# Two graph layers on eight cores: a unit of adjacency tiles stored tile by tile instead of row by row

### What is the reference?

```python
h = item_feat @ W_item.T + b_item
b = x @ W_user.T + b_user
x = layernorm(x + relu(adj @ h + b))            # first layer
msg = x @ W + B
weights = where(adj < 1, exp(-(1 / adj - 1) ** 2 / 0.5), 0)
x = layernorm(x + weights @ msg)                # second layer
```

### Which lines change?

A unit of two or three tiles lies in DRAM as one dense piece per tile. Partition p's row of the unit, 8192 bytes in one piece (6696 in the last block), becomes two pieces of 4096 bytes that lie 512 KB apart (three of 2232). The place in SBUF is the same. Units of a single tile keep their layout.

```diff
         def adj_of(x):
             rows, cols = area(x)
             at = pl.offset[x]
-            return adj[at:at + rows * cols].rearrange("(p n) -> p n", p=rows)
+            return adj[at:at + rows * cols].rearrange("(t p n) -> p t n", p=rows, n=width(x))
+
+        def raw_of(x):
+            rows, cols = area(x)
+            return raw[x % RAW][0:rows, 0:cols].rearrange("p (t n) -> p t n", n=width(x))
...
-                sync.dma_start(raw[x % RAW][0:rows, 0:cols], adj_of(x)).then_inc(raw_loaded[x % RAW], 16)
+                sync.dma_start(raw_of(x), adj_of(x)).then_inc(raw_loaded[x % RAW], 16)
...
-                    pool.dma_start(weights_of(u), adj_of(pl.unit_of_own[pl.uses[u][1]])).then_inc(weights_loaded[u], 16)
+                    pool.dma_start(weights_of(u).unsqueeze(1), adj_of(pl.unit_of_own[pl.uses[u][1]])).then_inc(weights_loaded[u], 16)
...
-            unit = units[at:at + rows * count * wide].reshape(rows, count, wide)
+            unit = units[at:at + rows * count * wide].reshape(count, rows, wide)
             for i, t in enumerate(tiles):
-                unit[0:pl.TILE[t], i, :] = part[pl.TILE_AT[t]:pl.TILE_AT[t + 1]]
+                unit[i, 0:pl.TILE[t], :] = part[pl.TILE_AT[t]:pl.TILE_AT[t + 1]]
```

### What did one profiled run look like?

How to read it: one execution, slowest core, us unless ns; L and a number is a source line. 1 busy time by engine, 2 the same in 40 slices (tenths; PEclk the granted TensorE clock), 3 DMA queues, 4 the chain that set the end, 5 groups by cost and what they waited for, 6 DMA issues and landing times.

```text
span 1373.4 us, 14917 instructions; the slowest of 8 cores (1368.8 to 1373.4 us)
## 1 busy us (share of the span) xinstructions
PE 1326.8 (97%) x5920; PEld 1040.9 (76%) x5920; DVE 1144.0 (83%) x996; ACT 1074.8 (78%) x795; POOL 23.3 (2%) x49
## 2 busy tenths in 40 slices
PE   6899989999999999999999999999999999989997
PEld 5678667777877777777777787777777877778784
DVE  4778789888888898788988898889888888889875
ACT  4566667887878887888788888888888778889974
POOL 1000000000000000000000000000000000000000
PEclk9999999999999999999999999999999999999999
DMA  9999999999999999999999999999999999998960
GB/s 281 319 316 332 307 331 311 335 318 322 332 319 323 321 331 310 322 334 332 334 332 318 335 331 318 332 332 335 334 311 312 331 327 329 319 302 252 302 200 19
DMA packets 68869, 425.87 MB, mean 310 GB/s; under 512 B 7918, under 2 KB 9808, under 8 KB 28864
## 3 DMA queue, kind: packets, MB, share of 16 engines
q1 hardware_dynamic: 63440, 406.07, 89.8%
q0 software_dynamic: 4784, 18.66, 4.7%
q10 hardware_dynamic: 576, 0.20, 0.1%
HBM read 421.05 MB, written 3.84 MB: 309 GB/s over the span
## 4 chain that ended last, share of the span: by engine, by line
PE 78%; DMA 11%; DVE 5%; ACT 4%; issue 2%; SPq 0%; DVEq 0%; ACTq 0%
PE stream L937 19%; PE stream L946 18%; PE stream L941 18%; DMA raw<-adj 11%; PE second_own L983 8%; PE first_own L946 2%; DVE low L866 2%; PE first_own L937 2%; ACT high L687 2%; PE first_own L941 2%; PE both_own L983 2%; PE spare L1006 1%; PE stream L960 1%; PE second_own L1038 1%; DVE weights L861 1%
## 5 line engine op out<-in xcount | busy, mean ns | idle before, releaser
L866 DVE TENSOR_TENSOR low<-raw,high 128x2048 fp32r<-128x2048 f32 (+2 forms) x427 | 885.1, 2083 | 191.9 <-ACT high L687 190.7
L687 ACT ACTIVATE high<-raw 128x2048 fp32r<-128x2048 f32 (+2 forms) x427 | 743.0, 1745 | 248.7 <-DMA raw<-adj 146.5
L937 PE MATMUL stream<-high,feat_high 128*128 128x512 f32 (+4 forms) x1422 | 389.5, 397 | 18.5 <-ACT high L687 10.1
L946 PE MATMUL stream<-low,feat_high 128*128 128x512 f32 (+4 forms) x1422 | 371.2, 384 | 7.4 <-DVE low L866 7.1
L941 PE MATMUL stream<-high,feat_low 128*128 128x512 f32 (+4 forms) x1422 | 368.6, 382 | 0.0
L937 PEld LDWEIGHTS stream<-high,feat_high 128*128 128x128 f32 (+2 forms) x1422 | 256.7, 191 | 74.6 <-ACT high L687 20.4
L946 PEld LDWEIGHTS stream<-low,feat_high 128*128 128x128 f32 (+2 forms) x1422 | 259.7, 190 | 67.4 <-DVE low L866 17.9
L941 PEld LDWEIGHTS stream<-high,feat_low 128*128 128x128 f32 (+2 forms) x1422 | 262.3, 190 | 52.5
L983 PE MATMUL second_own<-weights,msg 128*128 128x512 f32 x248 | 116.9, 594 | 0.0
L861 DVE SCALAR_TENSOR_TENSOR weights<-raw 128x1250 f32<-128x1250 f32 x66 | 96.0, 1454 | 0.0
L680 ACT ACTIVATE weights<-weights 128x1250 f32<-128x1250 f32 x69 | 85.1, 1234 | 1.1 <-DVE weights L861 0.9
(11 more groups left out here) (150 smaller groups left out, 643.5 us busy)
## 6 DMA issues: line engine op xcount, KB each, us to landing
raw<-adj SPq DMA_DIRECT2D x312, 1024.0 KB, 12.6
raw<-adj SPq DMA_DIRECT2D x78, 625.0 KB, 12.0
raw<-adj SPq DMA_DIRECT2D x25, 837.0 KB, 9.2
x_blk<-x_t POOLq DMA_DIRECT2D x8, 512.0 KB, 10.8
over<-adj POOLq DMA_DIRECT2D x6, 625.0 KB, 11.8
early_weights<-weights POOLq DMA_DIRECT2D x5, 625.0 KB, 11.0
raw<-early_weights SPq DMA_DIRECT2D x5, 625.0 KB, 4.2
y<-item_t POOLq DMA_DIRECT2D x10, 256.0 KB, 8.8
```

What stands on the lines that cost most here:

```text
L687: nc.scalar.activation(high[x % HALVES][0:rows, 0:cols], raw[x % RAW][0:rows, 0:cols], ACT.Copy).then_inc(high_ready, 1)
L866: nc.vector.tensor_tensor(low[x % RAW][0:rows, 0:cols], raw[x % RAW][0:rows, 0:cols], f32(high[x % HALVES][0:rows, 0:cols]), ALU.subtract) ...
L937: nc.tensor.matmul(acc, feat_high[0:TILE[t], t, :], move_high[0:TILE[t], i * wide_all + at:i * wide_all + at + wide], start=starts and i = ...
L946: last = nc.tensor.matmul(acc, feat_high[0:TILE[t], t, :], move_low[0:TILE[t], i * wide_all + at:i * wide_all + at + wide], start=False, s ...
```

### How fast was the old version?

| what | value |
| --- | --- |
| time, median of 3 | 1370.81 us (1370.02 to 1371.09) |
| span of the profiled execution, slowest core | 1373.4 us (cores 1368.8 to 1373.4) |
| PE, DVE, ACT busy | 1326.8, 1144.0, 1074.8 us |
| DMA moved | 425.87 MB in 68869 packets, mean 310 GB/s |
| packets under 8 KB | 28864 |

### Did it help?

New time over old: 1.0056, so slower.

The kernel became slower: 1378.51 us (median of 4, 1376.74 to 1379.15) against 1370.80 us (median of 4, 1370.02 to 1371.09), a ratio of 1.0056, 95% interval 1.0043 to 1.0068. That is 7.7 us.

A forecast was written before the change was run, and what follows sets the result against it. The prediction took TensorE to set the time as long as units land early enough, with the transfers having little to spare. It summed 1370.8 us + 2 us for smaller pieces = 1373 us, range 1364 to 1405.

The forecast's parts named there:

- The likeliest outcome by the prediction: Whole kernel: time within 0.2% of the one before, chance 0.43.
- slower was likelier than faster: Whole kernel: chance 0.42 of slower, 0.15 of faster by over 0.2%.
- smaller pieces cost a few per cent of the rate at most: DMA loads: halved rows lower the rate by a few per cent at most, part absorbed by ScalarE's lead over TensorE.
- bytes, buffers and arithmetic are not touched: Whole kernel: the change leaves bytes, buffers, arithmetic and order alone; nothing is taken off TensorE's path.
- in the middle of the run TensorE sets the time: Most of the run: TensorE busy 398.88 of 400 us, so it sets the time if units land early enough.
- the term for the smaller pieces: DMA loads, mostly the last block: smaller pieces add 0 to 5 us, taken as 2 us in the sum.
- a packet's time goes nearly by its bytes: DMA engines: memory, not a charge for each packet, limits the rate; 6696-byte rows at 320 GB/s, 8192-byte rows at 326.
- The rival that the prediction gave: DMA loads: fixed packet cost lowers the rate about 15%, under TensorE's pace; near 1540 us; no chance of its own.
- the place: The 0 to 5 us more fall mostly in the last block, where pieces are smallest, 2232 bytes.

The follow-up runs named there:

- first pair: Traces of the kernel before and of the changed kernel, one execution each, made before the follow-up experiments; profiled spans 1373.4 and 1374.7 us.

### Why was the prediction half right?

The main cause of the measured 1378.5 us (7.7 us more) is the number of packets, mostly in the stretches where the loads and not TensorE set the pace. With pieces as small as in the change but lying side by side in DRAM, 256 bytes of padding between them, the kernel took 1.0058 of the time before, as much as the change itself (1.0056); so it is not the distance of 512 KB. With block 0 alone cut in halves it took 1.0019, with block 0 alone cut in quarters 1.0069. Block 0 is the first of the nine blocks of columns, about the first 200 us, where TensorE waits for units that land late: on core 3 its waits for `high`, which ScalarE makes of a loaded unit, grew from 9.7 to 15.0 us with the small pieces side by side. The granted clock of TensorE doesn't explain it: from 5 to 230 us it was 0.984 in the kernel before, 0.976 with the padded pieces (means of the cores), and 0.976 as well with blocks 1 to 7 alone cut, where TensorE was level with the kernel before at 202 us. With block 0 in quarters it was 0.970, with the last block alone cut, on the same chip, 0.976; how much of the loss in quarters came by the clock is open.

The likeliest outcome by the prediction was a time within 0.2 per cent of the one before, and 0.56 per cent came. What held: that slower was likelier than faster; that smaller pieces cost a few per cent of the rate at most (325.6 to 319.4 GB/s, 1.9 per cent, from 5 to 230 us with the padded pieces); that bytes, buffers and arithmetic are not touched (425.87 MB in both, TensorE busy for 1326.8 and 1326.7 us); that in the middle of the run TensorE sets the time and hides most of the price. With blocks 1 to 7 alone cut there are 34944 further packets and 0.26 per cent of loss; block 0 has a seventh of those packets and 0.19 per cent.

What failed, first, was the term for the smaller pieces. The prediction allowed them 0 to 5 us, 2 in the sum, and gave no working from the few per cent of the rate to these microseconds. The loss was 7.7 us, outside of that; only the range up to 1405 us was wide enough to hold it. In block 0 the working would have come out: 1.9 per cent of 202 us is 3.8 us, and that is how far TensorE was behind by then with the padded pieces. Beside it stood the view that a packet's time goes nearly by its bytes, with no charge for each packet, because rows of 6696 bytes ran at nearly the rate of those of 8192. Two lengths that close can't tell: at 10 ns for each packet their times per byte differ by 0.6 per cent, and the two rates (320 and 326 GB/s) lay 1.8 per cent apart, the shorter rows the slower, which leaves room for such a charge. The mean times of one packet of the hardware queue, worked out from the packets in the traces, all cores; from 30 to 150 us the units loaded are those of block 0 and of the own columns:

```
                              30 to 150 us           400 to 1200 us
kernel before, first chip     8192 B: 380 ns         8192 B: 391 ns
padded pieces, first chip     2 x 196.1 = 392        2 x 198.6 = 397
block 0 halves, first chip    2 x 198.0 = 396        8192 B: 389
blocks 1 to 7, first chip     8192 B: 382            2 x 197.7 = 395
last block cut, second chip   8192 B: 388            8192 B: 391
block 0 quarters, second      4 x 104.9 = 420        8192 B: 391
kernel before, first pair     8192 B: 390            8192 B: 392
the change, first pair        2 x 198.7 = 397        2 x 198.1 = 396
```

A row cost 12 to 16 ns more in halves and 31 ns more in quarters while the loads set the pace, and 4 to 6 ns more in halves later; the first pair, of executions that don't show the 7.7 us, has 8 and 4. By the times: block 0 in quarters added 15024 / 16 = 939 packets to each DMA engine and 9.5 us, 10 ns for each; in halves 312 packets and 0.19 per cent of 1368.7, 2.6 us, 8 ns for each (9 and 12 ns by the medians). The Trainium skill, in "DMA: Bandwidth & Descriptors", section "Measured (HBM→SBUF, 128 partitions, SWDGE, issued from GpSimd)", reads a floor of about 10.5 ns a packet out of a 4 KB transfer. That is the time of a whole transfer over its packets, while the 8 to 12 ns here are for a packet of one of 16 engines that work at once, so the likeness of the numbers doesn't show that it is the same cost.

The rival that the prediction gave, a fixed cost of a packet by a line through the two queues' mean packets (379 ns for 8192 bytes, 447 ns for two of 4096, and so near 1540 us), had the right direction and far too large a size: 68 ns for a further packet, where the rows above show 10 to 16. The two queues can't be put on one line: from 30 to 150 us rows of the same 4096 bytes took 250 ns on the software queue in the kernel before, and 198 ns on the hardware queue in the kernel with block 0 cut in halves.

What failed, second, was the place. The prediction put most of the loss in the last block, where pieces are smallest. With that block alone cut the kernel took 0.9990 of the time before (0.9982 to 0.9999), though its rows did cost more there, 348 ns in three pieces and 328 in one. Most of the loss lies in block 0 and as block 1 begins: with the padded pieces side by side TensorE was 4.5 us behind at the 1000th matmul (252 us), and lost another 2.7 us by the 4000th (943 us), none in the last block (means of 8 cores, one execution each). From 5 to 230 us it was idle for 22.2 us of 225 in the kernel before and for 26.0 us with the padded pieces (means of 8 cores). The stretch that the prediction read, 400 to 800 us, was the one where the price is hidden: the rows from 30 to 200 us, with TensorE busy for 156 of 170 us at a DMA share of 1.00 (core 3), would have shown where the loads set the pace:

```profile
30.00:200.00 170.00, 156.22 (x698) 121.06 (x698) 132.16 (x99) 107.12 (x77) 9.66 (x18) 0.96 1.00 321
```

By the ratios the three parts make 0.19 + 0.26 - 0.10 = 0.35 per cent, the change 0.56; by the medians 3.7 + 4.4 - 0.9 = 7.2 us, the change 7.7. With the intervals of the parts (each about 0.1 wide to either side) that is not a contradiction, but it doesn't show that they simply add. Open too is why a further packet costs more in block 0 (12 to 16 ns a row) than in the middle (4 to 6 ns), and whether the cost is the DMA engine's own or the memory's for shorter pieces: no run here tells them apart.

### What carries over to other kernels?

Look for the stretch in which TensorE has gaps while the DMA share is 1.00, and price a change of the transfers there and not by the average or by the longest stretch: 4992 further packets in such a stretch cost 0.19 per cent, 34944 after it 0.26. A busy share near 1.00 says nothing of what a packet costs; the rate beside it does. Between rows of 8192 and 4096 bytes the price was small but there, some 8 to 16 ns for a further packet of an engine, so long rows are worth keeping where loads set the pace.

### What did the runs show of the hardware?

- Two pieces of a row 512 KB apart loaded as fast as two that were 256 bytes apart (1.0056 and 1.0058 of the time before).
- The kernel before took 1368.70 us on one chip and 1376.23 us on another, 0.55 per cent, as much as the change. Uncut rows of 8192 bytes took 380 ns on the first and 388 ns on the second from 30 to 150 us.
- With all 8 cores loading, the highest rate of a 50 us stretch on the mean of the cores was 340 GB/s a core in the kernel before (750 to 800 us, first chip), and 334 with the padded pieces (850 to 900 us). The Trainium skill, in "HBM Reference", section "Specifications (TRN2)", puts a core's share at about 358 GB/s when both of a pair stream. Both rates are below it, and no run here left a core idle.
